# Softmax sums accumulated by VectorE, their inverses spread by DMA, and earlier transfers of Q's diagonals

**Profile.** How to read it: one execution, slowest core, us unless ns; L and a number is a source line. 1 busy time by engine, 2 the same in 40 slices (tenths; PEclk the granted TensorE clock), 3 DMA queues, 4 the chain that set the end, 5 groups by cost and what they waited for, 6 DMA issues and landing times.

```text
span 3196.5 us, 81804 instructions
## 1 busy us (share of the span) xinstructions
PE 2648.5 (83%) x21905; PEld 2103.8 (66%) x21905; DVE 2591.2 (81%) x11585; ACT 2482.4 (78%) x11137; POOL 2208.4 (69%) x4328
## 2 busy tenths in 40 slices
PE   5688888888888888888888888988888888764886
PEld 4466666666677666666666766766666666544875
DVE  1798988888989889898888898888989889842543
ACT  3998898888889888888888888988888889811211
POOL 3567777767777777777777777777777777635665
PEclk7899999999999989999999999999989999877998
DMA  2001000010100010000001010001000000004986
GB/s 64 12 21 24 19 23 19 20 24 18 24 22 18 21 24 20 22 20 23 18 20 24 18 24 23 18 21 24 20 22 20 22 15 20 14 11 133 232 217 134
DMA packets 184208, 119.02 MB, mean 37 GB/s; under 512 B 100304, under 2 KB 175244, under 8 KB 183724
## 3 DMA queue, kind: packets, MB, share of 16 engines
q1 hardware_dynamic: 148864, 93.87, 10.7%
q0 software_dynamic: 34368, 19.34, 3.8%
q10 hardware_dynamic: 492, 0.45, 0.1%
HBM read 66.81 MB, written 33.40 MB: 31 GB/s over the span
## 4 chain that ended last, share of the span: by engine, by line
PE 38%; ACT 25%; DVE 15%; issue 7%; another core or an unknown queue 5%; DMA 4%; POOL 4%; SPq 1%; DVEq 1%; ACTq 0%; POOLq 0%
PE bank L1698 10%; ACT E L852 8%; DVE PR L1253 6%; ACT JK L864 5%; PE bank L1659 3%; DMA out<-E,X 3%; PE bank L1676 3%; ACT JL L877 3%; PE bank L1725 3%; ACT PTT L888 3%; PE bank L1656 2%; PE bank L1627 2%; DVE RD L1258 2%; PE bank L1672 2%
## 5 line engine op out<-in xcount | busy, mean ns | idle before, releaser
L864 ACT ACTIVATE JK<-S,thr 128x165 f32<-128x165 f32 x2688 | 1120.7, 423 | 10.8 <-POOL thr L612 3.4
L671 POOL DMA_INDIRECT slot_token<-TOKI,SLOT x512 | 539.3, 1053 | 224.2 <-issue 192.9
L650 POOL TENSOR_SCALAR X<-S,nt 128x165 f32<-128x165 f32 x1344 | 592.9, 459 | 80.3 <-DVE LIST L1136 71.8
L852 ACT ACTIVATE E<-bank,nb 128x165 f32<-128x165 f32 x1344 | 518.4, 408 | 117.4 <-POOL cnt L632 92.4
L864 ACT ACTIVATION_READ_ACCUMULATOR JK<-S,thr 128x1 f32 x2688 | 513.6, 191 | 0.0
L1253 DVE SCALAR_TENSOR_TENSOR PR<-S,TV,E 128x165 f32<-128x165 f32 x1344 | 455.6, 394 | 0.7 <-PE bank L1676 0.7
L1061 DVE TENSOR_SCALAR_CACHE_REDUCE S<-bank 128x165 f32<-128x165 f32 x1344 | 361.8, 319 | 67.0 <-PE bank L1656 31.9
L1136 DVE MAX8 LIST<-X 128x8 f32<-128x165 f32 x1344 | 351.5, 317 | 7.2 <-DVE X L1126 1.4
L1672 PE MATMUL bank<-IDENT,PR 128*128 128x128 f32 x1344 | 227.3, 287 | 129.4 <-DVEq L1244 71.7
L1126 DVE TENSOR_TENSOR X<-X,flip 128x495 int32<-128x495 int32 x448 | 296.8, 664 | 0.0
L1676 PE MATMUL bank<-IDENT,PR 128*37 128x128 f32 x1408 | 296.6, 293 | 0.0
(11 more groups left out here) (214 smaller groups left out, 6795.8 us busy)
## 6 DMA issues: line engine op xcount, KB each, us to landing
S<-in_w_gate SPq DMA_DIRECT2D x64, 192.0 KB
S<-in_w_up SPq DMA_DIRECT2D x64, 192.0 KB
E<-in_w_down SPq DMA_DIRECT2D x64, 192.0 KB
x_rows<-X SPq DMA_DIRECT2D x64, 160.0 KB
H<-in_txt SPq DMA_DIRECT2D x64, 128.0 KB
QA<-QT SPq DMA_DIRECT2D x512, 10.3 KB
QB<-QT SPq DMA_DIRECT2D x512, 10.3 KB
out<-OT SPq DMA_DIRECT2D x64, 128.0 KB
```

The source lines that it names most:

```text
L650: last = pool.tensor_scalar(X[n % DEEP][:, t % GROUP, :], S[r % 2][:, t, :], nt[r % 2][:, t:t + 1], DOWN, ALU.add, ALU.mult)
L671: pool.indirect_dma_start(slot_token, bass.IndirectOffsetOnAxis(SLOT[r % 2][:, 0, k:k + 1], 0), TOKI[r % 2][:, :], None, bounds_check=SLOT ...
L852: act.activation(E[r % 2][:, t, :], chunks(bS[g % 3], GROUP, T)[:, t % GROUP, :], ACT.Exp, bias=nb[:, t:t + 1], scale=-1.0, accum_out=sz[: ...
L864: act.activation(JK[:, t % 4, :], S[r % 2][:, t, :], ACT.Sign, bias=(t0, t1)[n][:, t:t + 1], scale=-1.0, accum_out=(c0, c1)[n][:, t:t + 1] ...
```

**Starting point.**

| what | value |
|---|---|
| time, median of 3 runs | 3195.46 us (3184.11 to 3195.62) |
| the profiled execution's own time | 3198.23 us |
| its span | 3196.5 us |
| busy: TensorE (PE), VectorE (DVE), ScalarE (ACT), GpSimd (POOL) | 2648.5, 2591.2, 2482.4, 2208.4 us |
| chain that ended last: PE, ACT, DVE | 38%, 25%, 15% |
| mean busy share of the 16 DMA engines in most slices | below 0.2 |
| granted TensorE clock | 0.923 |

**Reference program.**

```python
scores = jnp.einsum('bhid,bhjd->bhij', q, k) * scale
topk_scores, indices = jax.lax.top_k(scores, topk)      # topk = int(165 * 0.3) = 49
masked = jnp.full_like(scores, -jnp.inf)
masked = masked.at[bi, hi, ti, indices].set(topk_scores)
attn = jax.nn.softmax(masked, axis=-1)
out = jnp.einsum('bhij,bhjd->bhid', attn, v)
out = jnp.transpose(out, (0, 2, 1, 3)).reshape(Bx, Tx, Dx)
return out @ W_out.T + b_out
```

**Change tried.** The change takes the sums of the kept exponentials from the masking instruction itself (accum_out, one column of `den` for each tile). VectorE inverts the 128 x 21 sums, TensorE turns them into 21 rows, ScalarE copies them to LINE, one DMA files them in a DRAM tensor `inverses`, and two DMAs read them back, each head's 165 values broadcast over its 16 rows, into RD. The pass of the context against ones, its constant tiles, and the reciprocal of 128 x 330 elements go. In the transposes of the image keys' columns, the matmul with the identity that put the second block at partition 64 becomes a transpose of 101 columns for all pairs but the first, ahead of the transpose that overwrites the lower rows. In SyncE's queue Q's diagonal transfers move ahead of the stores, in halves with the inverses' transfers around them; the half that fills QA waits only for four of the seven groups of the previous scores, and the scores wait for each half by itself.

```diff
@@ -401,28 +404,42 @@
                 sp.wait_ge(s_fa, FA * b + 2 + half)
                 gated()
-                ahead(sp, s_score, NG * b, b - 1 if known(b) else b)
+                ahead(sp, s_score, NG * b if half else NG * (b - 1) + MIXED // GROUP + 1, b - 1)
                 gated()
                 for h in range(HALF * half, HALF * half + HALF):
                     dst, at = (QA, T * h) if h < HALF else (QB, LEAD + T * (h - HALF))
                     p = HD * (h % HALF)
-                    sp.dma_start(dst[p:p + HD, at:at + T], QT[p:p + HD, h // HALF, :]).then_inc(s_diag, 16)
+                    sp.dma_start(dst[p:p + HD, at:at + T], QT[p:p + HD, h // HALF, :]).then_inc(s_diag[half], 16)
+
+            def file_inverses(b):
+                sp.wait_ge(s_line, b + 1)
+                gated()
+                sp.dma_start(inverses, LINE[:, :]).then_inc(s_filed, 16)
+
+            def spread_inverses(b):
+                sp.wait_ge(s_filed, 16 * (b + 1))
+                gated()
+                ahead(sp, s_bd, BD * (b - 1) + 1, b - 1)
+                gated()
+                rows = inverses.rearrange("t p -> (t p)")[0:ROWS].rearrange("(k h a n) -> h a k n", k=KC, h=HALF, a=1)
+                for k in range(KC):
+                    sp.dma_start(RD[:, k, :], rows[:, :, k, :].broadcast_to([HALF, HD, T])).then_inc(s_rd, 16)
...
@@ -434,16 +451,21 @@
...
+                if has(i - 2):
+                    file_inverses(i - 2)
+                if has(i + 1):
+                    diagonal(i + 1, 0)
+                if has(i - 2):
+                    spread_inverses(i - 2)
+                if has(i + 1):
+                    diagonal(i + 1, 1)
+                if has(i - 3):
+                    store_x(i - 3, (r - 3) % RING)
+                    store_out(i - 3, (r - 3) % RING)
...
-                if has(i - 3):
-                    store_x(i - 3, (r - 3) % RING)
-                    store_out(i - 3, (r - 3) % RING)
-                if has(i + 1):
-                    diagonal(i + 1, 0)
-                    diagonal(i + 1, 1)
...
@@ -813,14 +825,15 @@
...
             def front_xt(b):
                 act.wait_ge(s_fp, FP * b + 1)
+                ahead(act, s_turned, b - 2, b - 3 if known(b) else b)
                 act.activation(XT[:, :, :], chunks(bF, KC, T), ACT.Copy).then_inc(s_fa, 1)
...
-                ahead(act, s_diag, DG * b, b - 1 if known(b) else b)
                 for k in range(KC):
+                    ahead(act, s_diag[k], DG * b, b - 1 if known(b) else b)
                     act.activation(QT[:, k, :], chunks(bF, KC, T)[:, k, :], ACT.Identity, bias=BQ[:, k:k + 1]).then_inc(s_fa, 1)
...
@@ -892,17 +905,24 @@
...
+            def line(b):
+
+                act.wait_ge(s_turned, b + 1)
+                if not known(b) or b:
+                    act.wait_ge(s_filed, 16 * b)
+                act.activation(LINE[:, :], bF[0:NT, 3 * P:4 * P], ACT.Copy).then_inc(s_line, 1)
...
@@ -1249,30 +1272,35 @@
...
+                    ahead(dve, s_inv, i, i - 1)
                 for t in MORDER[lo:hi]:
                     dve.scalar_tensor_tensor(PR[:, t, :], S[r % 2][:, t, :], TV[:, t:t + 1], E[r % 2][:, t, :],
-                                             ALU.is_le, ALU.mult).then_inc(s_prob, 1)
-
-            def back_ctx(b, r):
+                                             ALU.is_le, ALU.mult, accum_out=den[:, t:t + 1]).then_inc(s_prob, 1)
+
+            def inverse(b):
+
+                dve.wait_ge(s_sure, b + 1)
+                dve.wait_ge(s_prob, NT * (b + 1))
+                ahead(dve, s_turned, b, b - 1)
+                gated()
+                dve.reciprocal(inv[:, :], den[:, :]).then_inc(s_inv, 1)
+
+            def back_ctx2(b):
+                dve.wait_ge(s_rd, 16 * KC * (b + 1))
                 dve.wait_ge(s_bp, BP * b + 1)
-                dve.reciprocal(RD[:, :, :], chunks(bY, KC, T)).then_inc(s_bd, 1)
-
-            def back_ctx2(b):
-                dve.wait_ge(s_bd, BD * b + 1)
+                dve.tensor_tensor(CT[:, :, :], chunks(bX, KC, T), RD[:, :, :], ALU.mult).then_inc(s_bd, 1)
+
+            def back_res(b, r):
                 dve.wait_ge(s_bp, BP * b + 2)
-                dve.tensor_tensor(CT[:, :, :], chunks(bX, KC, T), RD[:, :, :], ALU.mult).then_inc(s_bd, 1)
...
@@ -1682,25 +1720,28 @@
...
-            def context(i, r, what):
-                if what == "sums":
-                    pe.wait_ge(s_trt, TR_N * (i + 1))
-                    pe.wait_ge(s_tri, TRI_N * (i + 1))
-                    ahead(pe, s_bd, BD * i, i - 1)
+            def turned(b):
+
+                pe.wait_ge(s_inv, b + 1)
+                pe.transpose(bF[0:NT, 3 * P:4 * P], inv[:, :], IDENT[:, :]).then_inc(s_turned, 1)
+
+            def values(i, r):
+                pe.wait_ge(s_trt, TR_N * (i + 1))
+                pe.wait_ge(s_tri, TRI_N * (i + 1))
+                ahead(pe, s_bd, BD * (i - 1) + 11, i - 1)
                 for hf in range(KC):
-                    o = chunks(bX if what == "values" else bY, KC, T)[:, hf, :]
+                    o = chunks(bX, KC, T)[:, hf, :]
                     skip = MIXED * P * hf
                     for n, (a, c) in enumerate(((0, 0), (0, 1), (1, 0), (1, 1))):
                         for g in range(4):
                             h = HALF * hf + 2 * g + a
                             p = PTT[:, T * h:T * h + T] if c == 0 else PTI[:, T * h - skip:T * h - skip + T]
-                            w = VZ[r][:, c, 2 * HD * h:2 * HD * (h + 1)] if what == "values" else (ONESZ, ONESH[hf])[c][:, a, :]
-                            last = pe.matmul(o[2 * HD * g:2 * HD * (g + 1)], w, p, start=(n == 0), stop=(n == 3),
-                                             skip_group_check=True)
+                            last = pe.matmul(o[2 * HD * g:2 * HD * (g + 1)], VZ[r][:, c, 2 * HD * h:2 * HD * (h + 1)], p,
+                                             start=(n == 0), stop=(n == 3), skip_group_check=True)
                 last.then_inc(s_bp, 1)
...
@@ -1672,9 +1705,14 @@
...
                 for p in range(2 * n, min(2 * n + 2, PAIRS)):
                     at = P * (p % 4)
-                    pe.transpose(bI[0:IMG, at:at + P], PR[:, p, 0:IMG], IDENT[:, :])
-                    last = pe.matmul(bI[UPPER:UPPER + IMG, at:at + P], PR[:, MIXED + p, 0:IMG], IDENT[:, :],
-                                     start=True, stop=True, skip_group_check=True)
+                    if p == 0:
+                        pe.matmul(bI[UPPER:UPPER + IMG, at:at + P], PR[:, MIXED, 0:IMG], IDENT[:, :],
+                                  start=True, stop=True, skip_group_check=True)
+                    else:
+
+                        hi = (MIXED + p) * T + IMG
+                        pe.transpose(bI[0:UPPER + IMG, at:at + P], rows[:, hi - UPPER - IMG:hi], IDENT[:, :])
+                    last = pe.transpose(bI[0:IMG, at:at + P], PR[:, p, 0:IMG], IDENT[:, :])
                 last.then_inc(s_tr, 1)
...
@@ -1369,6 +1397,8 @@
                     front_embed2(0)
                 if has(i):
                     take(i, r, 0)
+                if has(i - 2):
+                    inverse(i - 2)
                 if has(i - 3):
                     back_norm(i - 3, (r - 3) % RING)
                 if has(i):
@@ -1479,8 +1509,6 @@
                     small(i - 1)
                     mask(i - 1, (r - 1) % RING, 4, 6)
                     within(i - 1)
-                if has(i - 2):
-                    back_ctx(i - 2, (r - 2) % RING)
                 if has(i - 1):
                     mask(i - 1, (r - 1) % RING, 6, 8)
                     sure_rows(i - 1)
@@ -1641,8 +1671,10 @@
             def scores(i, g):
                 if g == 0:
-                    pe.wait_ge(s_diag, DG * (i + 1))
+                    pe.wait_ge(s_diag[0], DG * (i + 1))
                     pe.wait_ge(s_fg, FG * (i + 1))
+                if g == MIXED // GROUP:
+                    pe.wait_ge(s_diag[1], DG * (i + 1))
                 if g >= 3:
@@ -1775,6 +1816,7 @@
                 if has(i + 1):
                     front_xt(i + 1)
                 if has(i - 2):
+                    turned(i - 2)
                     transposes(i - 2, 1)
                 if has(i - 3):
                     back_route(i - 3)
@@ -1798,8 +1840,7 @@
                     front_v(i + 1)
                 if has(i - 2):
                     transposes(i - 2, 5)
-                    context(i - 2, (r - 2) % RING, "sums")
-                    context(i - 2, (r - 2) % RING, "values")
+                    values(i - 2, (r - 2) % RING)
                 if has(i + 1):
                     scores(i + 1, 0)
                 if has(i - 2):
@@ -931,6 +951,8 @@
                     exps(i, r, 2)
                 if has(i + 1):
                     front_xt(i + 1)
+                if has(i - 2):
+                    line(i - 2)
                 if has(i):
                     exps(i, r, 3)
                 if has(i - 2):
```

(57 more changed lines are left out.)

28 lines of the change are left out of this document (12 added, 16 removed).

**Predicted.** It took waits chaining the engines to bound each 42.85 us batch, TensorE holding the largest part. VectorE's net 2.8 us, partly taken back by ScalarE, became 2.3 us x 64 = 147 us: 3050 us expected, range 2980 to 3150.

**After the run.** New time over old: 0.9648, so faster.

| what | before | after |
|---|---|---|
| median of the runs | 3192.73 us | 3079.2 us (3074.84 to 3082.43) |
| ratio, 95% interval | | 0.9648 (0.9624 to 0.9672) |
| the profiled execution's own time, its span | 3198.23, 3196.5 us | 3077.82, 3076.1 us |
| chain: TensorE, ScalarE, VectorE, GpSimd | 38, 25, 15, 4% | 14, 47, 6, 13% |
| granted TensorE clock | 0.923 | 0.882 |

The account below looks back on a forecast made before the run.

Parts of the forecast that it names:

- The 2.3 us: Net saving forecast for each of the 64 batches, 147 us in all, with the experts' stage keeping its time.
- VectorE's sum of 2.8 us: VectorE's net saving a batch: 2.22 + 1.46 + 0.99 - 0.15 - 1.7 us.
- the pass is on the path: End of each period: the chain of waits goes through transposed products, L1698's matmuls (sums first, then values) and VectorE's reciprocal.
- the sums' half: TensorE's matmuls of L1698: removing the half that makes the sums takes off 4.29 us.
- 6 us with the transposes: TensorE, holding 38% of the chain: sums' half and image transposes together take off some 6 us.
- the wait for the sums, 1.46 us: VectorE's wait for TensorE's sums: the change removes it, 1.46 us a batch.
- 0.99 us of CT's wait: VectorE's wait before CT, the multiplication with the inverses: should shorten by up to 0.99 us a batch.
- the large reciprocal costs 2.22 us on VectorE's path: VectorE at the end of the period: removing the reciprocal of 128 x 330 elements saves 2.22 us a batch.
- 21 accumulator readings cost 1.7 us: VectorE's masking: probably one accumulator reading per product is added, 21 x 0.079 = 1.7 us a batch.
- the image transposes take 2.3 us off TensorE: L1676: a transpose replaces the 0.34 us two-instruction matmul for ten of eleven pairs; at 0.11 us each, about 2.3 us go.
- ScalarE takes part of the gain back: ScalarE gets one small copy, but its 37.8 us of work and its waits take back an unstated part.
- the new transfers would not be late: SyncE's queue: inverses have over half a period; rival, they land late and CT waits, about 3305 us, slower 0.08.

**Why the prediction was right, and which of its steps were not.**

The forecast was 3050 us, 2980 to 3150, with 0.87 for faster. Measured were 3079.2 us: inside the range, 29 us above the point, 1.8 us a batch instead of 2.3. That the point came so near is in part luck. The 2.3 us were VectorE's sum of 2.8 us less 0.5 us for ScalarE, which no row gave; two of the sum's terms were wrong with opposite signs, and half of the cause, the transposes, was not in it.

**The main cause.** The gain is TensorE work taken out ahead of results that other engines wait for, in two places that pay only together. With the pass of the context against ones put back alone the kernel took 3185.06 us, 106 of the 113.5 us (at most 18 of them by a stricter wait of TensorE that came back with it); with only the ten image matmuls put back it took 3165.37 us, 86 us. The two sum to more than the gain, and either saving alone is worth about 1% (image transposes alone on the kernel before: ratio 0.9894; the sums' change without them: 0.992). The 106 us are what the pass costs when it comes back; the new path of the sums costs something too, and with the transposes in place the whole change of the sums was worth 91.5 us (3164.31 to 3072.77 us on one chip). That is how two nearly equal paths behave: the longer one sets the period, and taking one away shows the other. One path is the pass against ones, the values' pass, CT (VectorE's multiplication with the inverses), masking, the taking of the next scores, exponentials; the waits of the exponentials (35 us in 800 before) vanish with the change and come back with the pass (38 us). The other is the transposes and the projections behind them; ScalarE's waits for KT, the keys' copies (11 us in 800 before), vanish and come back with the matmuls (25 us). Each stays gone when only the other's work is put back, and with the transposes alone on the kernel before KT's waits go and those of the exponentials stay. The additions are measured; that exactly these two paths cross is read from the waits.

**That the pass is on the path: right; its size: wrong.** The prediction took 4.29 us off TensorE for the sums' half, 6 us with the transposes; TensorE's busy time fell by 4.56 us a period in all. For VectorE it counted the wait for the sums, 1.46 us, which did go, and up to 0.99 us of CT's wait, of which 0.40 us went (0.99 to 0.59 us). In one period of each kernel, from the last copy of the transposed products to the start of CT, it took 7.96 us before (1563.68 to 1571.64) and takes 5.16 us after (1462.47 to 1467.63), 2.8 us less. What stayed is slower than what it was: the values' pass used to follow the sums' pass and ran its matmuls mostly at the full clock, and now it stands first behind TensorE's wait. Its line in the tile and source views, before and after:

```profile
L1698 PE MATMUL bank<-PTT,VZ x576: 300/303/482, 838.0 to 1569.9; 128*32 128x165 f32 x192
```

```profile
L1739 PE MATMUL bank<-PTT,VZ x640: 300/482/485, 802.4 to 1589.0; 128*32 128x165 f32 x160
```

The median went from 303 to 482 ns. With the pass put back into the changed kernel it is 303 ns again:

```profile
L1760 PE MATMUL bank<-PTT,VZ x576: 300/303/482, 832.8 to 1569.9; 128*32 128x165 f32 x192
```

Busy times with the clock as the third number from the right, for the wait and for the pass in one period after:

```profile
1459.60:1462.50 2.90, 0.11 (x2) 0.00 (x0) 2.80 (x11) 1.50 (x6) 2.26 (x6) 0.69 0.10 19
1462.50:1467.40 4.90, 4.84 (x64) 3.65 (x64) 3.45 (x26) 4.90 (x24) 3.66 (x7) 0.50 0.24 75
```

TensorE worked 0.11 us in 2.9 us, and then the granted clock was 0.50, the 1.2 GHz level, for the whole pass. The Trainium skill, TensorE: Matmul & The Clock Gate, in the section What's actually happening, says that a monitor sets the array's clock by how busy it has been lately, at 1.2 GHz when idle; the trace agrees in this period, and the other periods are mixed (300 ns at the least, 485 at the most).

**That the large reciprocal costs 2.22 us on VectorE's path: wrong.** With the pass back, the reciprocal on top changed 3185.06 to 3191.45 us. Behind the sums it filled the wait for the values: VectorE's waits there fell from 64 to 31 us in 800. So the reciprocal costs next to nothing as long as the pass is there, and the pass alone costs nearly all of the gain. What it would cost without the pass no run shows.

**That 21 accumulator readings cost 1.7 us: wrong.** The trace shows 21 x 0.079 us of them, but eight maskings in a row take 2.41 us without and 2.49 us with them, about 0.2 us a batch. With the readings removed the kernel took 3088.85 us, no less than with them. This error (1.5 us too much cost) and the one on the reciprocal (2.2 us too much gain) had opposite signs, so that VectorE's sum of 2.8 us looked sounder than it was. The reciprocal of the 128 x 21 sums took 0.285 us, where I had said 0.15.

**That the image transposes take 2.3 us off TensorE: kept, but not carried through.** I counted it in TensorE's 6 us and left it out of the period's sum, which went by VectorE alone; it is one of the two halves of the cause, 86 us when taken out again.

**That ScalarE takes part of the gain back: right, but without a price.** Its work stayed at 37.09 us a period and its idle time fell to 4.25 us, so it is now the engine that leads. Two more passes over score tiles, 53 us of ScalarE work, made the kernel 51.7 us slower than the same kernel beside it; its waits took up little of it. The Trainium skill, Perfetto Trace Analysis, in the section Identifying the Most-Contended Engine, says to optimise the engine of the highest occupancy first. After the change that agrees here (ScalarE is busy 92% of the stretch from 800 to 1600 us, and what was added to it showed nearly one for one). Before it, VectorE was the busiest, 716.92 of 800 us, but its largest single instruction was worth 6 us or less beside the pass, and what VectorE waited for, a pass on TensorE with its 699.32 us, was worth 106 with its wait.

**That the new transfers would not be late: right.** VectorE's waits for CT (13.3 us in 800) are put down to TensorE's values, and the last transfer of the inverses in that stretch was issued 11.7 us before the last CT. With Q's diagonal transfers moved back behind the stores the kernel took 3076.4 us: their new place is not part of the gain in the changed kernel.

Left open: why the kernel without the readings was slower than the changed one, 1.3 to 1.7% by the ratios (its own control on that chip was not run), and how the saving would split if ScalarE had less to do.

**What to carry to other kernels.**

In a software pipeline over several engines, price a removal by the wait that opens or closes behind it, in time order: an instruction that runs while its engine would wait for the next operand is nearly free up to the length of that wait. When two near-equal paths share the period, test each part both ways: here each was worth about 1% alone, and about 3% when taken out of the whole. Afterwards add a known amount of work to the engine that leads the chain; 51.7 us for 53 us says where to look for the next gain.

**What the runs showed of the hardware.**

- A VectorE accumulator reading behind scalar_tensor_tensor is nearly covered by the next instruction: maskings of 128 x 165 fp32 start 0.31 us apart with it and 0.30 us without, though the profile shows it as 0.079 us of busy time.
- Less work can make the rest slower: with the sums' pass gone, the matmuls of the values' pass went from 303 to 482 ns at the median, as it now runs right behind TensorE's wait, in the period shown at a granted clock of 0.50; with the pass put back they took 303 ns again. The mean clock fell from 0.923 to 0.882 while the kernel got 3.5% faster.
- The matmul instruction of a transpose of 101 columns takes no longer than that of 37: 0.273 and 0.275 us at the mean. The weight load, which overlaps, does: 0.174 and 0.114 us. The groups of instructions after, 1000 to 1400 us:

```profile
L1715 PE MATMUL bank<-IDENT,PR 128*37 128x128 f32 x104 | 26.1, 275 | 0.0
...
L1714 PE MATMUL bank<-IDENT,PR 128*101 128x128 f32 x94 | 23.6, 273 | 0.0
...
L1714 PEld LDWEIGHTS bank<-IDENT,PR 128*101 128x101 f32 x94 | 16.3, 174 | 0.0
...
L1715 PEld LDWEIGHTS bank<-IDENT,PR 128*37 128x37 f32 x104 | 11.8, 114 | 1.9 <-issue 1.9
```
